# Softplus taken chunk by chunk under one activation table set, with the joint set preloaded in the norms

## What was changed

In `layernorm`, the dummy logarithm at the start of ScalarE's part becomes a preload of the table set that holds both the logarithm and the exponential. In `scan_inputs` the same set is preloaded before softplus; the pieces become the four chunks of 512 tokens with both halves (128 x 1024 elements, as before); ScalarE takes exponential and logarithm of one piece before it goes to the next; GpSimd multiplies pieces 0 and 2 and VectorE pieces 1 and 3, each of VectorE's products right behind its addition.

```diff
-                    act.activation(spare[:], ones[:, 0:1], ACT.Ln)
+                    act.preload_act_table_set("natural_log_exp_and_others")
...
-                pieces = [lambda v, j=j, t=t: v[:, j, t:t + T // 2] for j in range(HV) for t in (0, T // 2)]
-                POOL_SHARE = 2
+                pieces = [lambda v, c=c: v[:, :, c * CH:(c + 1) * CH] for c in range(NC)]
+                POOL_PIECES = (0, 2)
...
-                    for step, (func, kw) in enumerate(((ACT.Exp, dict(scale=-1.0)), (ACT.Ln, dict(bias=ones[:, 0:1])))):
-                        for k, piece in enumerate(pieces):
-
-                            act.wait_ge(*((v_abs, HV * NC) if step == 0 else (soft_exp, k + 1)))
-                            act.activation(piece(delta), piece(delta), func,
-                                           **kw).then_inc(soft_exp if step == 0 else soft_ln, 1)
+                    act.preload_act_table_set("natural_log_exp_and_others")
+                    act.wait_ge(v_abs, HV * NC)
+                    for k, piece in enumerate(pieces):
+                        act.activation(piece(delta), piece(delta), ACT.Exp, scale=-1.0).then_inc(soft_exp, 1)
+                        act.wait_ge(soft_exp, k + 1)
+                        act.activation(piece(delta), piece(delta), ACT.Ln, bias=ones[:, 0:1]).then_inc(soft_ln, 1)
...
-                    for k, piece in enumerate(pieces[:POOL_SHARE]):
+                    for k in POOL_PIECES:
                         pool.wait_ge(delta_ready, k + 1)
-                        pool.tensor_tensor(piece(u), piece(u), piece(delta), ALU.mult)
+                        pool.tensor_tensor(pieces[k](u), pieces[k](u), pieces[k](delta), ALU.mult)
...
                     for k, piece in enumerate(pieces):
                         dve.wait_ge(soft_ln, k + 1)
                         dve.tensor_tensor(piece(delta), piece(delta), piece(vmax), ALU.add).then_inc(delta_ready, 1)
-                    for k, piece in list(enumerate(pieces))[POOL_SHARE:]:
-                        dve.wait_ge(delta_ready, k + 1)
-                        dve.tensor_tensor(piece(u), piece(u), piece(delta), ALU.mult)
+                        if k not in POOL_PIECES:
+                            dve.wait_ge(delta_ready, k + 1)
+                            dve.tensor_tensor(piece(u), piece(u), piece(delta), ALU.mult)
```

## What the kernel has to compute

```python
def _layernorm(x, axis=-1, eps=1e-05):
    m = jnp.mean(x, axis=axis, keepdims=True)
    v = jnp.var(x, axis=axis, keepdims=True)
    return (x - m) / jnp.sqrt(v + eps)
...
        u = silu(jnp.moveaxis(uc, 2, 1) + conv_b)
        xp = u @ W_x
        dt, Bm, Cm = jnp.split(xp, [DT_RANK, DT_RANK + N_STATE], axis=-1)
        delta = jax.nn.softplus(dt @ W_dt + b_dt)
        A = -jnp.exp(A_log)
        y = selective_scan(u, delta, A, Bm, Cm)
...
    x = x + ga * _L0_attn_ref(h, L0_attn_A_log, ...)
    h = _layernorm(x, axis=-1) * (1 + cb) + sb
    x = x + gb * _L0_ffn_ref(h, L0_ffn_Wg, L0_ffn_W1, L0_ffn_W2, L0_ffn_W3)
```

## Where the time went without the edit

| | us |
|---|---|
| median of 3 runs | 799.05 (798.55 to 800.51) |
| the profiled execution, timed | 798.74 |
| its span in the profile | 796.9 |
| PE busy / DVE busy / POOL busy / ACT busy | 561.2 / 519.4 / 438.9 / 351.3 |

### Its profile

The page is one execution under the profiler, slowest core; times in us unless marked ns, Lnnn a source line. Parts: engine busy times, 40 slices in busy tenths (PEclk is TensorE's granted clock), DMA queues, the critical chain, the costliest instruction groups (busy, mean ns, idle before and its releaser), DMA issues. The chain is left out here.

```text
span 796.9 us, 8281 instructions
## 1 busy us (share of the span) xinstructions
PE 561.2 (70%) x2238; PEld 347.8 (44%) x2238; DVE 519.4 (65%) x834; ACT 351.3 (44%) x595; POOL 438.9 (55%) x348
## 2 busy tenths in 40 slices
PE   6681477775777677459999664999597832877772
PEld 3230122222222224337777433888357721766661
DVE  3574999999999973833443254899949746333333
ACT  4776544343443426223333245688653531322332
POOL 2065599898997981037777402787300002477770
PEclk9895689999999998569999957999797975899995
DMA  4000545433345317701111232200000010111115
GB/s 122 4 7 3 117 108 114 97 106 105 100 105 111 98 48 217 211 23 51 51 54 49 63 79 88 71 0 0 0 1 0 14 41 20 30 54 51 50 49 166
DMA packets 43975, 53.40 MB, mean 67 GB/s; under 512 B 6304, under 2 KB 28896, under 8 KB 43552
## 3 DMA queue, kind: packets, MB, share of 16 engines
q1 hardware_dynamic: 38944, 42.70, 19.6%
q0 software_dynamic: 4992, 10.23, 4.3%
HBM read 44.39 MB, written 8.52 MB: 66 GB/s over the span
## 5 line engine op out<-in xcount | busy, mean ns | idle before, releaser
L1084 PE MATMUL PS<-prod,ident 128*128 128x512 f32 x256 | 135.1, 658 | 37.3 <-POOL prod L1149 32.9
L1149 POOL TENSOR_TENSOR prod<-st,cs 128x1024 f32<-128x1024 f32 x64 | 149.0, 2351 | 17.5 <-DVE st L1188 17.5
L1188 DVE TENSOR_TENSOR_SCAN st<-PS,st,db 128x512 f32<-128x512 f32 x128 | 156.0, 1275 | 0.0
L1120 ACT ACTIVATE PS<-delta,a_neg 128x512 f32<-128x512 f32 x128 | 88.1, 691 | 113.9 <-DVE st L1188 113.9
L539 POOL DMA_INDIRECT xb_f<-h_rows_f,src_f x78 | 75.5, 968 | 60.6 <-DVE src_f L636 37.5
L446 PE MATMUL PS<-expert_w,xt_f 128*128 x312 | 103.3, 456 | 0.1
L547 POOL DMA_INDIRECT y_rows_f<-ob_f,dest_f x78 | 76.9, 985 | 47.6 <-DVE ob_f L663 29.3
L1084 PEld LDWEIGHTS PS<-prod,ident 128*128 128x128 f32 x256 | 50.2, 206 | 98.3 <-POOL prod L1149 51.0
L504 ACT ACTIVATE sg_f<-PS 128x352 f32<-128x352 f32 (+1 forms) x78 | 33.1, 424 | 118.4 <-PE PS L446 118.4
L658 DVE TENSOR_TENSOR hid_f<-sg_f,PS 128x352 f32<-128x352 f32 (+1 forms) x78 | 36.8, 472 | 73.3 <-PE PS L446 52.7
L446 PEld LDWEIGHTS PS<-expert_w,xt_f 128*128 128x128 f32 x312 | 55.9, 199 | 16.3 <-issue 2.8
(11 more groups left out here) (276 smaller groups left out, 1040.8 us busy)
## 6 DMA issues: line engine op xcount, KB each, us to landing
cs<-bc_rows SPq DMA_DIRECT2D x64, 256.0 KB, 3.5
bb<-bc_rows SPq DMA_DIRECT2D x20, 256.0 KB, 4.4
yb_f<-y_rows_f SPq DMA_DIRECT2D x16, 256.0 KB, 5.0
expert_w<-in_w SPq DMA_DIRECT2D x2, 1408.0 KB, 7.9
expert_w<-in_w SPq DMA_DIRECT2D x4, 512.0 KB, 9.4
h_rows_f<-rows_f SPq DMA_DIRECT2D x8, 256.0 KB, 2.3
expert_w<-in_w SPq DMA_DIRECT2D x2, 1024.0 KB, 5.9
xb_f<-h_rows_f,src_f POOLq DMA_INDIRECT x78, 2.5
```

Source lines behind the costliest of these rows:

```text
L1084: mm = pe.matmul(bank(Y_BANK + j), ident[:], prod[:, n % RP, j, :], start=(n == 0), stop=(n == NS - 1))
L1120: act.activation(bank(DA_BANK + (n % RA) * HV + j), delta[:, j, c * CH:(c + 1) * CH], ACT.Exp, scale=a_neg[:, j, n:n + 1]).then_inc(da_rea ...
L1149: pool.tensor_tensor(prod[:, n % RP], st[:, n], cs[:, n % RC, :].unsqueeze(1).broadcast_to([P, HV, CH]), ALU.mult).then_inc(prod_ready, 1)
L1188: dve.tensor_tensor_scan(st[:, n, j, :], bank(DA_BANK + (n % RA) * HV + j), db[:, n % RB, j, :], initial=st[:, n, j, CH - 1:CH], op0=ALU.m ...
```

## Expected

The prediction took the change to act at two kinds of serial place, table loads in three norms and softplus: 3.8 + 3.2 = 7.0 us, 799.05 - 7.0 = 792.0 us, range 789.8 to 795.0.

## On the chip

The edit saved 1.1% of the run time.

The changed kernel took 789.96 us, the median of 6 runs (783.69 to 792.64). The ratio to them is 0.9886, with a 95% interval from 0.9854 to 0.9918: about 9.1 us less, between 6.6 and 11.7. Measured a second time beside other runs of the kernel before it was 0.9893 (0.9866 to 0.992), about 8.6 us less. The profiled execution fell from a span of 796.9 to one of 788.3 us.

The account below looks back on a forecast made before the run.

Parts of the forecast that it names:

- A load in each norm, 3 x 1.283 us: Three norms: ScalarE's second table load, between logarithms and exponentials, goes away, saving 3 x 1.283 = 3.8 us.
- Softplus, 3.2 us: Softplus: VectorE's first addition starts at 67.3 instead of 71.55, 4.2 us earlier; less 1 us given back, 3.2 us.
- gave back 1 us for late pieces and collisions: Softplus: later pieces somewhat late for VectorE, and GpSimd's second product meeting VectorE near the end, cost 1 us.
- No gain in the scan: Scan behind softplus: it may lose a load but waits for VectorE's first input term, so nothing is counted.
- The rival, eight loads in softplus for 801.5 us: Softplus: preloaded set not kept, eight loads, stage ends near 85, no gain in norms, 801.5 us; slower given 0.02.
- the two terms in the sum: Norms' loads, 3.8 us, and softplus, 3.2 us, summing to 7.0 us saved.
- the experts a microsecond either way: The experts' later stages: they may shift by a microsecond in either direction.

## Afterwards

### Why the prediction was half right: the places and the cause, but not the size

The prediction said faster by 7.0 us, to 792.0 us with a range from 789.8 to 795.0. The kernel's median of 789.96 us lies just inside the low end; compared with the six runs of the kernel before (median 798.80 us) it gained 9.1 us, and 798.80 - 9.1 = 789.7 us lies 0.1 us past it. A second measurement gave 8.6 us. The interval of the first reaches from 6.6 to 11.7 us and so includes the forecast 7.0; that the terms were too small is read from the traces, not from the total.

**The main cause.** ScalarE no longer loads a table between a logarithm and the exponential behind it, and softplus no longer lets VectorE wait for all four exponentials. The first gives 1.42 us in each of three norms, 4.3 us in all; the second, with the load of softplus itself, gives 3.77 us. Together that is 8.0 us of serial time, and each part was seen by itself: with the norms' preload alone the three places shrank by 4.3 us and the kernel took 791.6 us; with the softplus change alone softplus, from its first exponential to the last product, shrank from 17.66 to 13.89 us and the kernel took 791.81 us.

**A load in each norm, 3 x 1.283 us: right place, 0.14 us short each.** The prediction took the load's own length. Measured from the start of the last logarithm to the start of the first exponential it is 2.00 us before and 0.58 us after. Without the load the exponential overlaps the logarithm by 0.11 us; with the load between them it started 1.31 us after the logarithm's end. The Trainium skill's page "ScalarE: Activation LUTs", section "Table sets: the hidden batching unit", says that a logarithm and an exponential need one load if the set that holds both is used; the trace agrees, with the three loads of the norms gone. Its section "What ACT_TABLE_LOAD costs" gives 1283 ns for the load and about 1380 ns more for a drain, 2.66 us for a switch. The trace agrees on 1283 ns, but a switch here cost 1.42 us all told, and the measurement decides.

**Softplus, 3.2 us: right mechanism, 0.6 us short.** The first addition was forecast 4.2 us earlier and came 4.1 us earlier, counted from the first exponential (2.34 instead of 6.46 us). The prediction then gave back 1 us for late pieces and collisions. The measured give-back is 0.35 us: the eight operations behind it (VectorE's four additions and the four products) took 11.55 instead of 11.20 us. VectorE and GpSimd take turns on these operations, which all read two tiles of SBUF, and the first product of GpSimd fills part of the time in which VectorE waits for the next logarithm. With only ScalarE's order put back (four exponentials, then four logarithms) softplus took 16.24 us, so 1.42 us are the load and 2.35 us the order. With only GpSimd's share put back to the first two pieces it stayed at 13.89 us: the new share is no part of the gain. The Trainium skill's page "GPSIMD Engine Reference", section "Specifications", says that GpSimd and VectorE share their way to SBUF, and contend where VectorE has two inputs there; the trace agrees, with an addition of 1.23 us alone and 2.67 us beside GpSimd.

**No gain in the scan: right.** The prediction counted nothing for the load ahead of the scan's exponentials. That load is gone, and the scan took 219.15 us for 219.14: in both VectorE began its first scan step 2.29 us after the start of the block, once its own first input was made, and the load had been hidden under that.

**The rival, eight loads in softplus for 801.5 us, did not come.** It supposed that each function would fetch its own set again. The set stayed loaded: softplus shows one load. The set outlives a block: with the softplus change alone, the unchanged norm behind the scan lost its load as well.

**The failed step is the size of the two terms in the sum.** A load was put at its own 1.283 us where taking it away gave 1.42 us, three times; and the give-back in softplus was put at 1 us where it was 0.35 us. The terms came to 3.8 + 3.2 = 7.0 us where the serial stretches gave up 8.0 us. That is 1.0 of the 2.1 us by which the first measurement missed, and 1.0 of the 1.6 us in the second; the cause of the rest is not shown.

**What stays open.** Time at these places was not paid one for one. With 4.3 us taken out of the norms alone the kernel won 6.7 us (interval 4.8 to 8.6), with 5.2 us taken out by the softplus change alone 7.2 us (5.3 to 9.0), and with 4.5 us put in, one more load in each of the three norms, it lost only 2.2 us (0.9 to 3.7). So the kernel before is some 2 us slower than these would have it. The traces show which blocks can move by so much. The loop of the first experts took from 102.63 to 106.63 us in eight traces, where the prediction allowed the experts a microsecond either way, with TensorE's wait for gathered rows at 0.5 us in the fastest and 6.7 us in the slowest, at the same granted clock. The block of the scan's inputs took 37.4 to 40.0 us, with its four last products at 3.78 us in both traces of the changed kernel and the one with GpSimd's share put back, where TensorE was granted its lower level, and at 1.98 us in the other five. One movement goes with the kernel: the attention's features and the attention with the fourth norm took 153.8 and 154.0 us where the third norm was as before, and 151.8 to 152.4 us in the six traces where it was shorter or longer, with a granted clock of 0.58 and 0.59 against 0.67 to 0.72 in the first 9 us of the features. That would account for about 1.5 us with the norms changed alone and with the loads added, but not for the softplus change alone, whose trace has the longer time. In the changed kernel's two traces these 1.6 and 2.1 us nearly cancel with the 2.3 us that the scan's inputs lost, which is in keeping with its gain lying near the 8.0 us. One trace of most kernels is too few to tell a habit from chance.

### What to carry to other kernels

Where a logarithm and an exponential follow each other on ScalarE, look for a table load between them in the groups, and ask what waits behind it: on a serial stretch it cost its length and the overlap that it prevents, 1.42 us here; under another engine's wait, ahead of the scan, it cost nothing. One set for both functions also frees the order of the work: here, taking piece after piece won more (2.35 us) than the load it saved (1.42 us). Size such a change on the blocks of the timeline, since the whole moves by several microseconds with gathers and the clock, and two parts that are each worth 4 or 5 us can both measure 7.

### What was not expected of the hardware

A table set stayed loaded through a whole block of other work: with the softplus change alone, the set loaded for softplus served the norm behind the 219 us of the scan, with no load in between. The same four matrix products took 1.98 us in one trace and 3.78 us in another (granted clock 0.84 and 0.50 of the stretch) after nearly the same work and the same 0.68 us gap. And TensorE's wait for gathered rows in one loop of 39 blocks went from 0.5 to 6.7 us between two traces in which the loop's work was the same.
